# Rows of h stored in their own step and counted apart from gate rows, with other orders in the attention steps and the tail

## What was changed

Rows of h of a batch are sent at the end of the step that routes it, on `rows_out`; the gate rows stay in the next step, on a counter of their own (`gates_out`). `load_mod` waits for gate rows alone, and `h2` is rewritten after the h rows alone. On VectorE the division by the denominators (`normalise`) stands ahead of a mask, k's second maximum ahead of the first scan, and the first attend step masks ahead of the reciprocals. In the tail GpSimd adds x and bias before it makes the gated weights; the LayerNorm, the transposes, the logits and the top choices of batch 6 (`r`) come sooner in the queues of VectorE, ScalarE and TensorE. Ahead of the gathers the token index is computed in one operation straight to integers, and GpSimd waits for that one alone; the other indices are waited for at the first scatter.

```diff
--- before.py
+++ after.py
@@ -343,7 +343,7 @@
         ga_in = [sem(f"ga_in{p}") for p in range(2)]
         mod_in = [sem(f"mod_in{p}") for p in range(2)]
         x1_out = [sem(f"x1_out{p}") for p in range(2)]
-        rows_out = sem("rows_out")
+        rows_out, gates_out = sem("rows_out"), sem("gates_out")
         w1_in = [sem(f"w1_in{q}") for q in range(2)]
         w2_in = [sem(f"w2_in{q}") for q in range(2)]
         gathered = [[sem(f"gathered{q}_{t}") for t in range(SLOT_TILES)] for q in range(2)]
@@ -423,7 +423,7 @@
 
             def load_mod(b):
 
-                wait(sp, rows_out, 32 * (b.n - 1))
+                wait(sp, gates_out, 16 * (b.n - 1))
                 sp.dma_start(mod_all[b.p][:, :, :].rearrange("p m d -> p (m d)"),
                              mod_dram[b.n, SB * D:MODS * D].partition_broadcast(P))\
                     .then_inc(mod_in[b.p], 16)
@@ -512,7 +512,7 @@
                 if early:
                     load_x(early)
                 if last_route:
-                    rows_of(last_route)
+                    rows_gate(last_route)
                 if front:
                     load_ga(front)
                 if route:
@@ -522,23 +522,21 @@
                 if front and not is_last(front):
                     den_to_dram(front)
                     den_by_rows(front)
+                if route:
+                    rows_h(route)
                 if front:
                     v_by_heads(front)
 
-            def rows_of(b):
+            def rows_h(b):
                 sp.wait_ge(S["row_on"], 2 * (b.n + 1))
-                rows_h(b)
-                rows_gate(b)
-
-            def rows_h(b):
                 sp.dma_start(row_tiles[b.n, :, :, 0:ROW_G], h2[:, :, :]).then_inc(rows_out, 16)
 
             def rows_gate(b):
                 sp.dma_start(row_tiles[b.n, :, :, ROW_G:ROW],
-                             mod_all[b.p][:, 2, :].unsqueeze(1).to_broadcast([P, TILES, D])).then_inc(rows_out, 16)
+                             mod_all[b.p][:, 2, :].unsqueeze(1).to_broadcast([P, TILES, D])).then_inc(gates_out, 16)
 
             def tail(a, r):
-                rows_of(before(r))
+                rows_gate(before(r))
                 load_mod(a)
 
                 sp.wait_ge(S["x1_on"], TILES * (r.n + 1))
@@ -551,7 +549,6 @@
                 sp.wait_ge(mod_in[a.p], 16 * (a.h + 1))
                 rows_gate_end(a)
 
-                sp.wait_ge(S["row_on"], 2 * (r.n + 1))
                 rows_h(r)
                 rows_gate(r)
 
@@ -667,7 +664,7 @@
             def row_h(b, xhat):
 
                 gp.wait_ge(mod_in[b.p], 16 * (b.h + 1))
-                wait(gp, rows_out, 32 * b.n)
+                wait(gp, rows_out, 16 * b.n)
                 gp.wait_ge(S["xhat_on"], TILES * (b.n + 1))
                 for t in range(TILES):
                     gp.tensor_tensor(h2[:, t, 0:D], xhat[:, t, :], mod_all[b.p][:, 1, :], ALU.mult)\
@@ -705,9 +702,8 @@
                 gp.tensor_tensor(shift2[:, at], negm2[:, at], rstd2[:, at], ALU.mult).then_inc(S["rstd2_on"], 1)
 
             def tail(a, r):
-                gp.wait_ge(ga_in[a.p], 16 * (a.h + 1))
+                x_and_bias(a)
                 gate_weights(a)
-                x_and_bias(a)
                 norm2(r)
                 row_h(r, xhat)
                 norm2_tiles(a, slice(0, TILES - 1), 4 * a.n)
@@ -728,6 +724,8 @@
 
             def scatter(e):
                 q = e % 2
+                if e == 0:
+                    wait(gp, S["tok_on"], 4)
                 wait(gp, S["scat"], 16 * SLOT_TILES * e)
                 for t in range(SLOT_TILES):
                     at = SLOT_TILES * e + t
@@ -740,8 +738,9 @@
                         .then_inc(S["scat"], 16)
 
 
-            wait(gp, S["tok_on"], 4)
-            wait(gp, rows_out, 32 * BATCH)
+            wait(gp, S["tok_on"], 1)
+            wait(gp, rows_out, 16 * (BATCH + 1))
+            wait(gp, gates_out, 16 * (BATCH - 1))
             wait(gp, gb_out, 16)
             for p in range(2):
                 wait(gp, x1_out[p], 16 * BATCH // 2)
@@ -955,11 +954,11 @@
             def tail(a, r):
                 lower(a, 1)
                 rden_rows_of(a)
+                normalise_x1(r)
                 lower(a, 2)
-                normalise_x1(r)
+                route_h(r, RH_ORDER[0])
                 lower(a, 3)
-                for k in RH_ORDER:
-                    route_h(r, k)
+                route_h(r, RH_ORDER[1])
                 route_e(r)
                 act.wait_ge(S["rstd2_on"], 4 * (a.n + 1))
                 x1_tiles(a, xhat_end, range(TILES - 1))
@@ -1414,16 +1413,16 @@
                 scores(a, 2)
                 out_project(a, 0)
                 numerator(a, 1)
-                scores(a, 3)
                 wait(pe, rden_all, KH)
                 route_h(r, RH_ORDER[0])
+                scores(a, 3)
                 out_project(a, 1)
-                numerator(a, 2)
                 pe.wait_ge(S["h2T_on"], KH * r.n + 1)
                 route_h(r, RH_ORDER[1])
+                numerator(a, 2)
                 update_state(a, 2)
+                route_logits(r)
                 out_project(a, 2)
-                route_logits(r)
                 numerator(a, 3)
                 out_project(a, 3)
                 turn_tile(a, 0)
@@ -1784,7 +1783,7 @@
                     v.tensor_tensor(weights_end[:, :, :], weighted[:, 0, :, :], weighted[:, 1, :, :], ALU.add)\
                         .then_inc(weights_end_on, 1)
                     return
-                wait(dve, rows_out, 32 * b.n)
+                wait(dve, rows_out, 16 * b.n)
                 v.tensor_tensor(h2[:, :, D:D + EXPERTS], weighted[:, 0, :, :], weighted[:, 1, :, :], ALU.add)\
                     .then_inc(S["row_on"], 1)
 
@@ -1858,7 +1857,10 @@
                 if front and is_first(front):
                     first_step(early, front)
                     return
-                if attend:
+                if attend and is_first(attend):
+                    mask(attend, 0)
+                    invert_den(attend)
+                elif attend:
                     invert_den(attend)
                     mask(attend, 0)
                 if route:
@@ -1875,15 +1877,15 @@
                     q_max(front, 1)
                     k_max(front, 0)
                 if attend:
+                    normalise(attend, 0)
                     mask(attend, 2)
-                    normalise(attend, 0)
                 if early:
                     early_stats(early)
                 if attend:
                     residual(attend, 0)
                 if front:
+                    k_max(front, 1)
                     k_sum(front, 0)
-                    k_max(front, 1)
                 if attend:
                     keep_state(attend, 1)
                 if front:
@@ -1929,10 +1931,10 @@
             def tail(a, r):
                 before = batch(r.h - 1, 1)
                 residual(r, 3)
+                mean2(r)
                 route_lists(before)
                 keep_state(a, 0)
                 mask(a, 1)
-                mean2(r)
                 normalise(a, 0)
                 keep_state(a, 1)
                 mask(a, 2)
@@ -1942,12 +1944,12 @@
                 residual(a, 1)
                 normalise(a, 2)
                 keep_state(a, 2)
+                keep_carry(before)
+                keep_logits(r)
+                route_top(r)
                 residual(a, 2)
                 for t in range(TILES - 1):
                     mean2_tile(a, t)
-                keep_carry(before)
-                keep_logits(r)
-                route_top(r)
                 normalise(a, 3)
                 done, mark = chain(r)
                 route_choose(r, mark)
@@ -1974,12 +1976,13 @@
 
 
             dve.wait_ge(S["lists_on"], BATCH - 1)
+            v.scalar_tensor_tensor(out=tok_i[:, 0, :], in0=lists[:, 0, :], scalar=float(P), in1=lists[:, 1, :],
+                                   op0=ALU.mult, op1=ALU.add).then_inc(S["tok_on"], 1)
             v.scalar_tensor_tensor(out=tok_f[:, 0, :], in0=lists[:, 0, :], scalar=float(P), in1=lists[:, 1, :],
                                    op0=ALU.mult, op1=ALU.add).then_inc(S["tok_on"], 1)
             v.tensor_scalar(tok_f[:, 1, :], lists[:, 2, :], -float(TOKENS), float(TOKENS), ALU.mult, ALU.add)\
                 .then_inc(S["tok_on"], 1)
-            dve.wait_ge(S["tok_on"], 2)
-            v.tensor_copy(tok_i[:, 0, :], tok_f[:, 0, :]).then_inc(S["tok_on"], 1)
+            dve.wait_ge(S["tok_on"], 3)
             v.tensor_tensor(tok_i[:, 1, :], tok_f[:, 1, :], tok_f[:, 0, :], ALU.add).then_inc(S["tok_on"], 1)
 
             def weights_lo(e, q, w, raw, hi, lo):
```

## What the kernel has to compute

```python
mod = (silu(c) @ wmod).reshape(8, 6, 1, 256)          # sa, ca, ga, sb, cb, gb for each batch
h = layernorm(x) * (1 + ca) + sa
q, k, v = phi(proj(Wq, h)), phi(proj(Wk, h)), proj(Wv, h)   # phi = elu + 1
# in chunks of 128 tokens, carrying S = sum of k^T v and z = sum of k
num = mask(q k^T) v + q S
den = sum(q * (cumsum(k) + z))
x = x + ga * ((num / den) @ Wo.T + bo)
h = layernorm(x) * (1 + cb) + sb
dot = h @ expert_embeddings.T                          # top 2, softmax over the two
weights = weights where cumsum(chosen) <= 512, else 0
for each expert e:                                     # its 512 tokens
    y = relu(h[idx[e]] @ first[e].T) @ second[e].T * weights[idx[e], e]
    final[idx[e]] += y
x = x + gb * final
```

## Where the time went without the edit

| | |
|---|---|
| time, median of 3 runs | 430.06 us (427.98 to 430.34) |
| time of the profiled execution | 429.89 us |
| span of the profiled execution | 428.2 us |
| mean granted TensorE clock | 0.935 |
| PE busy | 357.1 us (83%) |
| DVE (VectorE) busy | 303.6 us (71%) |
| POOL (GpSimd) busy | 228.9 us (53%) |
| ACT (ScalarE) busy | 223.7 us (52%) |

### Its profile

How to read it: one execution, slowest core, us unless ns; L and a number is a source line. 1 busy time by engine, 2 the same in 40 slices (tenths; PEclk the granted TensorE clock), 3 DMA queues, 4 the chain that set the end, 5 groups by cost and what they waited for, 6 DMA issues and landing times.

```text
span 428.2 us, 10580 instructions
## 1 busy us (share of the span) xinstructions
PE 357.1 (83%) x4042; PEld 304.2 (71%) x4042; DVE 303.6 (71%) x864; ACT 223.7 (52%) x395; POOL 228.9 (53%) x279
## 2 busy tenths in 40 slices
PE   3695989989979978998987997986189999999980
PEld 0553768778768767777877877974079999879970
DVE  7572594899897689897897786869618667566730
ACT  1764556765755754863772772447035555434510
POOL 4233125494293274473555543571267888888664
PEclk9999799999999989998998998997569999999996
DMA  8203402503712631550560460586278888886444
GB/s 249 97 0 77 150 4 64 193 8 74 242 48 63 184 114 38 164 162 20 132 211 11 109 194 2 152 277 205 76 207 237 208 170 195 226 227 132 55 51 49
DMA packets 50285, 54.32 MB, mean 127 GB/s; under 512 B 6838, under 2 KB 42551, under 8 KB 50239
## 3 DMA queue, kind: packets, MB, share of 16 engines
q1 hardware_dynamic: 43070, 40.98, 32.4%
q0 software_dynamic: 7168, 12.72, 15.0%
HBM read 31.84 MB, written 17.65 MB: 116 GB/s over the span
## 4 chain that ended last, share of the span: by engine, by line
PE 30%; DVE 18%; POOL 17%; DMA 15%; issue 9%; SPq 6%; ACT 3%; POOLq 1%; DVEq 0%
DMA token_rows<-mod_all 6%; POOL out L735 5%; SPq L482 4%; POOL h L673 4%; PE bank L1120 4%; PE bank L1234 3%; DMA x_sb<-x 3%; DMA rden_rows<-rden_flat 2%; POOL kcum L631 2%; DVE in_slot L1832 2%; POOL h L677 2%; PE quad L1176 2%; PE quad L1450 2%; PE quad L1451 2%; PE quad L1452 2%
## 5 line engine op out<-in xcount | busy, mean ns | idle before, releaser
L735 POOL DMA_INDIRECT out<-x,tok_i x32 | 52.4, 1636 | 16.5 <-DVE x L2014 8.3
L724 POOL DMA_INDIRECT xg<-token_rows,tok_i x32 | 35.3, 1104 | 24.7 <-DVE tok_i L1983 13.2
L673 POOL TENSOR_TENSOR h<-xhat,mod_all 128x256 f32<-128x256 f32 x28 | 25.1, 926 | 36.1 <-DMA token_rows<-mod_all 31.3
L1176 PE MATMUL quad<-qT,k_bd 32*128 32x128 f32 (+1 forms) x1024 | 38.5, 281 | 5.1 <-ACT sT L818 4.2
L1234 PE MATMUL bank<-wog,oT 128*128 128x256 f32 x128 | 37.5, 418 | 6.1 <-DVE oT L1684 6.1
L1176 PEld LDWEIGHTS quad<-qT,k_bd 32*128 32x128 f32 x1024 | 34.0, 190 | 11.2 <-ACT sT L818 4.9
L1694 DVE TENSOR_TENSOR sT<-quad,causal_sub 128x512 f32<-128x512 f32 x64 | 40.5, 673 | 1.0 <-PE quad L1176 1.0
L1012 ACT ACTIVATE in_hi<-quad 128x512 fp32r<-128x512 f32 x32 | 19.1, 598 | 40.9 <-PE quad L1452 40.5
L818 ACT ACTIVATE sT<-quad 128x256 f32<-128x256 f32 x64 | 23.0, 382 | 31.3 <-DVE sT L1694 31.3
L647 POOL TENSOR_TENSOR x<-x_sb,bo_g 128x256 f32<-128x256 f32 x32 | 22.3, 731 | 31.5 <-issue 31.3
L1450 PE MATMUL bank<-w_hi,in_hi 128*128 128x256 f32 x128 | 37.0, 289 | 0.3 <-DVE in_lo L1999 0.3
(11 more groups left out here) (227 smaller groups left out, 1004.1 us busy)
## 6 DMA issues: line engine op xcount, KB each, us to landing
x_sb<-x SPq DMA_DIRECT2D x8, 512.0 KB, 4.5
v_bd<-v_tok SPq DMA_DIRECT2D x32, 128.0 KB, 2.5
out<-x SPq DMA_DIRECT2D x8, 512.0 KB, 6.3
token_rows<-mod_all SPq DMA_DIRECT2D x8, 512.0 KB, 6.3
w_sb<-w1T SPq DMA_DIRECT2D x8, 512.0 KB, 4.2
w_sb<-w2T SPq DMA_DIRECT2D x8, 512.0 KB, 5.5
token_rows<-h SPq DMA_DIRECT2D x7, 528.0 KB, 5.0
rden<-rden_rows SPq DMA_DIRECT2D x56, 64.0 KB, 2.3
```

Source lines behind the costliest of these rows:

```text
L673: gp.tensor_tensor(h2[:, t, 0:D], xhat[:, t, :], mod_all[b.p][:, 1, :], ALU.mult)\
L724: gp.indirect_dma_start(out=xg[q][:, t, :], out_offset=None, in_=rows, in_offset=bass.IndirectOffsetOnAxis(ap=tok_i[:, 0, at:at + 1], axis=0),
L735: gp.indirect_dma_start(out=out_rows, out_offset=bass.IndirectOffsetOnAxis(ap=tok_i[:, 1, at:at + 1], axis=0), in_=y_sb[q][:, t, :], in_of ...
L1176: last = mm(quad[:, r, to], k_bd[b.p][at, k, 2 * t + c, :, :], qT[b.p][at, k, t * P + c * SUB:(t + 1) * P], start=True, stop=True)
```

## Timing with the edit

Run time went down by 2.8%.

| | before | after |
|---|---|---|
| time, median | 429.02 us (426.84 to 430.34) | 416.51 us (415.87 to 418.51) |
| ratio to before | | 0.9721, 95% interval 0.9664 to 0.9779 |
| span of the profiled execution | 428.2 us | 414.1 us |
| mean granted TensorE clock | 0.935 | 0.944 |
| PE / DVE / POOL / ACT busy | 357.1 / 303.6 / 228.9 / 223.7 us | 351.4 / 304.0 / 230.7 / 222.6 us |

The median of before is a little lower than at the head of this document, since more runs stand in it. The kernel is 12.5 us faster by the medians, and the two profiled spans differ by 14.1 us. A ratio is the time of a kernel over that of the kernel before in executions taken with it, with a 95% interval behind it.

A forecast was written before the change was run, and what follows sets the result against it. The prediction took the wait for gate rows in five attention steps to bind: 11.7 us there, plus 1, 2.5 and 0.3 elsewhere, about 15.5 us, less 2.5 for traffic, giving 417 us, likely 411.5 to 424.

The forecast's parts named there:

- The mechanism: In five routed steps GpSimd's products for h await the gate rows' 6.19 us transfer through one counter, delaying q times kcum.
- main term: Attention part: the five later routed steps fall to the length of the free one, 5 x 2.34 = 11.7 us.
- four small terms: Gains of 2.5 us in the tail, 1 us at k's maximum, 0.3 us before the first gather; 2.5 us off for traffic.
- the tail: GpSimd's additions and bias product, moved ahead of the gate weights, fill an idle wait: 3.5 us, of which 2.5 counted.
- k's maximum: In the steps, k's second maximum no longer stands behind a 1.27 us scan on VectorE; 1 us counted over all steps.
- the token index: Ahead of the first gather a few small operations fall away, about 0.3 us.
- the amount taken off for traffic: In the steps, h's rows travel beside v copies and the reciprocals' round trip, so x may land late; 2.5 us deducted.
- the supposed floor: The routed step of 31.20 us with no earlier batch's rows to store, taken as the length the five later steps reach.
- strongest way to a slower kernel: Traffic delays reciprocals and x by 3 us in each of five steps; TensorE awaits batch 6's transposes: 432 us; slower 0.06.

## Review

### Why the prediction was right, and what in it was not

The forecast was 417 us with 411.5 to 424 likely, that is 13 us off 430.06; 416.51 was measured, 12.5 us off 429.02. The mechanism was right, and its main term came out near. The four small terms were all too large: three gains (the tail, k's maximum, the token index) and the amount taken off for traffic. That they cancelled to within 1 us is luck.

**The main cause: one counter for two transfers.** GpSimd's products for h waited for the gate rows of an earlier batch (512 KB, 6.19 us in the step looked at) only because they shared a counter with h's rows, which alone lie in the buffer that it rewrites. Behind h in GpSimd's queue stood q times the running sum of k, for which TensorE then waited 9.5 us in five steps. With the rows alone changed, the kernel took 419.03 us against 428.51 (ratio 0.9797, 0.9736 to 0.9859); with everything else changed but the rows, 432.47 against 429.38. So the rows carry the gain. With h's rows left in the next step and only counted apart it took 421.07 us, so the counter is most of it; the earlier sending is about 2 us by the medians and not told from nothing by the intervals. The whole change took 2.5 us less than the rows alone, and that too lies within the intervals.

**The five steps were forecast to lose 11.7 us and lost 12.4.** The forecast took the one step without the wait, 31.2 us, as the floor of all five. Three of the first four came to 30.9 to 31.0 us, one stayed at 33.0: VectorE waited 2.2 us for x in it, as in the kernel before; TensorE then waited 2.8 us and ran at half clock for some 3 us. The last step went below the supposed floor, from 33.0 to 28.9 us: it loads no x and takes no statistics of a coming batch, so the step chosen as its measure was not one like it. The two errors cancelled.

**A wait costs more than its length.** In the step from 103.9 us of the kernel before, TensorE idled 2.2 us, and then ran at half clock:

```profile
core 0: us, PE busy (x) PEld busy (x) DVE busy (x) ACT busy (x) POOL busy (x), PEclk, DMA share, GB/s
124.00:126.00 2.00, 0.53 (x28) 0.39 (x20) 2.00 (x5) 0.77 (x2) 2.00 (x3) 1.00 0.00 0
126.00:127.00 1.00, 0.24 (x9) 0.27 (x13) 0.96 (x4) 0.00 (x0) 0.85 (x2) 1.00 0.00 0
127.00:128.00 1.00, 1.00 (x18) 0.62 (x10) 0.90 (x6) 0.28 (x1) 0.91 (x2) 0.53 0.06 16
...
129.00:130.00 1.00, 1.00 (x6) 1.00 (x6) 0.00 (x0) 0.00 (x0) 0.35 (x1) 0.50 0.22 63
130.00:131.00 1.00, 1.00 (x11) 0.85 (x10) 0.31 (x2) 0.50 (x1) 0.00 (x0) 0.76 0.01 2
131.00:132.00 1.00, 1.00 (x9) 0.95 (x8) 0.86 (x5) 0.09 (x1) 0.00 (x0) 1.00 0.15 33
```

The granted clock is 1.00, that is 2.4 GHz, up to the gap, 0.50 (1.2 GHz) from 127 to beyond 130 us, and 1.00 again from 131. The step is 2.3 us shorter after the change (31.0 against 33.3): TensorE's busy time there fell from 29.68 to 28.63 us, the other 1.25 us are idle time. Over the five steps 6.0 of 12.6 us are busy time. The Trainium skill, "TensorE: Matmul & The Clock Gate", Part 1, says that "the default state is throttled, and activity releases the throttle"; this trace agrees, with 0.50 right behind the gap and 1.00 again once TensorE had been at work. Not every wait had this cost: with everything changed but the rows, TensorE waited 2.76 us in one step and the granted clock stayed at 1.00. The forecast noted the clock of 0.95 and used whole steps, so it held this cost without a price of its own.

**k's maximum sooner on VectorE: forecast 1 us, none found.** With the new orders on VectorE alone, the division's among them, the kernel took 429.50 us against 428.51 (ratio 1.0023, 0.9995 to 1.0051). The scan of 1.27 us, behind which the maximum stood, lay in the chain of waits of the first routed step, which has no gate rows to wait for; yet that step took 31.27 us with these orders and 31.16 before, so something else then ended as late, and no run shows what. In the five later steps the wait for the gate rows remained. Beside the rows the orders add nothing that the runs can show: the first four steps took 125.6 us with the rows alone and 125.9 with all of the change. The last step took 29.6 and 28.9.

**The tail: forecast 2.5 us, 0.35 us found.** GpSimd's 3.5 us of additions were moved ahead, and batch 6's LayerNorm did start sooner: 2.8 us after the output projection of batch 6, where it was 5.2 us. But from that projection to the end of batch 7's third one TensorE took 14.1 us before and 14.2 after. It lost a wait of 1.1 us for the normalised rows, and got the logits' 0.6 us ahead of that projection in exchange, besides a wait of 0.2 us for the lists; the rest of the balance, 0.4 us, isn't accounted for. From there to the first gather VectorE is the busiest engine in both traces (17.9 of 20.3 us before, 16.5 of 19.5 after), but putting batch 7's residual ahead of batch 6's routing on it again made the tail 0.4 us longer (35.56 against 35.12), so its order there is not what gave the gain back. The tail's orders alone took 428.66 us (ratio 1.0003, 0.9965 to 1.0040). The step that failed here: the forecast took 3.5 us off one engine's queue as nearly free, and took only 1 us off for what the others had to do meanwhile.

**The token index: forecast 0.3 us, nothing found.** The first gather starts 0.4 us sooner, and takes that much longer. Its first two instructions after the change, and with the rows alone, where the index is as before:

```profile
292.23 1.81 POOL L720 DMA_INDIRECT xg<-token_rows,tok_i  x1 [13.74 <-DVE tok_i L1986]
294.35 1.00 POOL L720 DMA_INDIRECT xg<-token_rows,tok_i  x1 [0.30 <-issue]
```

```profile
293.45 1.37 POOL L721 DMA_INDIRECT xg<-token_rows,tok_i  x1 [13.25 <-DVE tok_i L1981]
295.13 1.00 POOL L721 DMA_INDIRECT xg<-token_rows,tok_i  x1 [0.30 <-issue]
```

The second starts 2.1 us after the first in the one and 1.7 us in the other, and so it is in all traces with the new index and without it. The first gather runs beside VectorE's next work, two subtractions for the expert's weights (`w_lo`), and in all eight traces it ends 0.04 to 0.05 us behind their end (294.04 and 293.99 us after the change, 308.37 and 308.33 before). They start 0.80 to 0.83 us after the last operation on the lists with either index, so the first gather ends 3.2 us after the start of that operation in both, however soon the index is ready. No run moves these subtractions, so that they hold the gather up is read from the times alone.

**The traffic that was feared did not come.** The forecast took 2.5 us off for h's rows beside the other transfers, and its strongest way to a slower kernel was 3 us of delay in each step. By the medians the gate rows landed in 4.9 to 5.1 us in the three kernels that send h's rows earlier and in 6.0 to 6.3 in the five that send both together; h's own rows landed in 3.6 to 4.0 us instead of 5.0. The loads of x (3.8 us after, 4.5 before) and the reciprocals' store (2.1 and 1.6) differ no more than among the kernels with the rows sent as they were (3.9 to 4.6, 1.6 to 2.1). So this deduction of 2.5 us, which was wrong, paid for gains of 3.8 us in the tail, the orders and the index, of which 0.4 us came, and the total came out right by luck.

**What stays open.** The expert part took between 120.9 and 124.2 us in the eight traces, and no run isolates why; it isn't part of the explanation. Nor was it settled why the new orders lengthen the steps by about 0.5 us each while the gate rows are still waited for; TensorE's wait for q times the sum of k is longer there, 11.6 us with the orders alone against 9.5. All stretches come from one execution of each kernel.

### What to carry to other kernels

Give each transfer whose landing somebody waits for its own counter: a reader that rewrites one buffer should not wait for a transfer out of another. Where a queue in program order stands behind such a wait, look at what it holds further back; here the wait hurt through the work two places behind it, and where TensorE's own wait fell under 1 us, three steps of four were as short with two thirds of GpSimd's wait left (31.0 to 31.3 us) as with none of it. When one step serves as the floor for others, check that it loads and computes the same things, and count a reordering only if the path that it shortens is the one that ends last.

### What was not expected of the hardware

TensorE's clock fell to half behind a gap of 2.33 us in the last step of the kernel before and stayed at 1.00 behind one of 1.54 us in the kernel with the tail's orders alone; the steps differ by 2.2 us, more than the gaps do. The fall came late there: the gap ended at 261.0 us, and the clock was 1.00 until 263 us, 0.80 in the next microsecond and 0.50 from 264 to 267. And the length of one gap does not settle it: in one step with everything changed but the rows the clock stayed at 1.00 behind a gap of 2.76 us, and in one step with the rows only counted apart it fell to 0.50 in the second of two gaps of 1.2 us, which ended at 148.5 and 151.3 us.

GpSimd and VectorE slowed each other where they met. VectorE's scan took 1.21 us (median) before and 1.50 after; the first scan of the step from 42 us, with no GpSimd instruction beside it, took 1.21 us before and 1.22 after. In the step from 102.3 us after the change one ran beside the end of GpSimd's second pass for h, which took 3.74 us for four, and the start of q times the sum of k:

```profile
118.22 1.75 DVE L1659 TENSOR_TENSOR_SCAN kcum<-ones,kT 128x512 f32<-128x512 f32 x1
```

Before, that pass took 2.80 us in the step from 103.9 us, with no scan beside it. There the two scans ran beside GpSimd's first pass and kept their 1.21 us, while the pass took 4.66 us for four, against 2.81 after. The Trainium skill, "GPSIMD Engine Reference", section 1, lists GpSimd's SBUF interfaces as shared with VectorE, in contention with instructions that have two inputs in SBUF, as this scan has; the trace agrees, with these durations.
